# Layer 1's recurrence: states summed over a head's rows by 0/1 products in column groups, and one projection per batch

## The chip, the cores and the metric

One Trainium2 chip, one of its cores. The metric is device time in microseconds of one execution, as the median of several runs. The profile is of one further execution, which has a time of its own.

## The reference, cut to what matters

Two layers over x of 4 batches, 1024 tokens, 128 features. Layer 0 (attention with a distance bias, and a mixture of experts) is not touched. Layer 1 normalises x, runs a linear recurrence `s`, multiplies it by a gate `g = silu(ffn)` and adds the product to x. The recurrence, for 16 heads of 8 keys e and 8 values f:

```python
def step(state, inp):                      # state: B, H, E, E
    qt, kt, vt, dt = inp
    state = state * dt[..., None] + kt[..., None] * vt[:, :, None, :]
    out_t = jnp.einsum('bhe,bhef->bhf', qt, state)
    return (state, out_t)
...
y = jnp.swapaxes(ys, 0, 1).reshape(Bx, Tx, Dx)
return y @ o_w.T
```

## The kernel before

Layer 1 is `layer1`. Its 32 steps are n = 8 b + f: batch b, value column f. A step holds the state of all heads and keys for one f as 128 rows (16 heads x 8 keys) by 1024 tokens. Per step, with the profile's names:

- PE, `made_rows(n + 1)`: the values, repeated over a head's 8 key rows, into made_ps (f32 at L1713 for batch 0, bf16 at L1716 later, with 48-row weights).
- DVE, `scan(n)`: made_ps times k (L1491), then the recurrence along the tokens (L1495) into `state`, two buffers.
- POOL: `state` times q into q_state (L1592), tile `WT`, two buffers; for step n it waits until PE has used step n - 2 (`shared`).
- PE, `share(n - 2)`: each of the 8 token tiles of q_state is loaded as 128x128 weights, and o_w of this f, repeated over the keys (o_w_rep), streams through in 128 columns (L1770). It sums over keys and heads and projects at once, and s_ps gathers the 8 steps of a batch.

Around it runs a list of side jobs, `steps_of_layer1`, which gives each step its `aux` jobs: transposes, k, q, decay and v of the next batch, and the feed-forward (zt, hid at L1752 and L1753, out at L1758). Their results go through two PSUM banks (aux_ps) in turn; a job waits until the result two jobs before has been taken, by ACT (`take`) or DVE. Each engine works its own list in order. PE's order in a step is: the side jobs other than out, `made_rows(n + 1)`, out, `share(n - 2)`.

After a batch ACT copies s_ps to s (`take_share`, L1666, at the batch's end plus one step), and POOL multiplies it with the gate and adds it to x (`add_share`). For the last batch DVE does that (L1531, L1534), in halves, and SP stores each half. ACT also loads its function tables on the way (ACT_TABLE_LOAD), and L1462, L1453 are small DVE instructions of routing and normalisation.

f32 products show as two instructions each in the profile (x2), bf16 products as one.

## Time and profile before

| | |
|---|---|
| median of 3 runs | 1719.71 us (1719.32 to 1724.67) |
| profiled execution: its own time, its span | 1716.44 us, 1714.7 us |
| busy over the span: PE, DVE, ACT, POOL | 92%, 85%, 70%, 78% |
| mean granted clock of TensorE | 0.977 of 2.4 GHz |
| layer 1 in the span | from about 1467 us to the end |

The span runs from the first to the last instruction. Busy shares are means over stages with different limits. A row of the timeline or the chain begins with its start and its length in us; in a timeline, the brackets give the idle time of the engine before it and what ended that. A granted clock of 1.00 is 2.4 GHz, 0.50 is 1.2 GHz.

### The profile page before, as it was taken

What the parts mean: (1) busy time and instruction counts of PE and PEld (TensorE: products, weight loads), DVE (VectorE), ACT (ScalarE), POOL (GpSimd) and SP (SyncE); (2) the same over time, 40 slices, a digit from 0 to 9 for tenths busy, and PEclk for the clock granted to TensorE, in tenths of its full rate; (3) what the DMA queues carried; (4) which work ended last, traced back from release to release, by engine and by line L of the source; (5) the groups of instructions that cost most, each with busy time, mean ns of one, the idle gap of its engine ahead of it and who ended that gap; (6) DMA issues with size and microseconds to landing.
All of it is one profiled execution on the core that took longest, in us unless ns stands there. A gap on an engine that the chain in (4) does not pass through costs nothing. (4 is left out here: it accounts for less than half of the span.)

```text
span 1714.7 us, 41230 instructions
## 1 busy us (share of the span) xinstructions
PE 1575.2 (92%) x13088; PEld 878.3 (51%) x13088; DVE 1453.9 (85%) x3110; ACT 1193.1 (70%) x1871; POOL 1339.4 (78%) x756
## 2 busy tenths in 40 slices
PE   4879999866999999999999999999999999689988
PEld 3435655332555555555555555555555555355666
DVE  8878988996889889898898988989888897476766
ACT  6536544546888888888888888888888888444431
POOL 6676846856999999999989998998998997443445
PEclk9899999998999999999999999999999999899999
DMA  5466856769999989999999999989989999200110
GB/s 171 146 181 191 223 159 178 196 185 206 198 198 236 194 187 237 195 190 232 191 196 223 205 192 223 205 190 221 207 186 225 208 190 173 72 19 6 26 32 25
DMA packets 735176, 296.52 MB, mean 173 GB/s; under 512 B 630192, under 2 KB 697778, under 8 KB 735104
## 3 DMA queue, kind: packets, MB, share of 16 engines
q1 hardware_dynamic: 732304, 292.17, 75.7%
q0 software_dynamic: 2048, 3.15, 1.0%
q8 instruction: 27, 0.44, 0.1%
q10 hardware_dynamic: 768, 0.53, 0.1%
q14 instruction: 29, 0.24, 0.0%
HBM read 101.34 MB, written 58.85 MB: 93 GB/s over the span
## 5 line engine op out<-in xcount | busy, mean ns | idle before, releaser
L1284 POOL TENSOR_TENSOR probs_lo<-probs 128x1024 bf16<-128x1024 f32 x512 | 955.9, 1893 | 105.5 <-ACT probs L1242 86.6
L1242 ACT ACTIVATE probs<-scores,neg_max 128x1024 f32<-128x1024 f32 x512 | 586.8, 1147 | 164.7 <-DVE neg_max L1163 162.7
L1163 DVE CUSTOM_DVE_ANT_0 scores<-score_ps,bias_tab 128x1024 f32<-128x1024 f32 x512 | 607.9, 1221 | 51.8 <-issue 48.7
L1069 PE MATMUL score_ps<-x 128*128 128x512 bf16 x1024 | 308.0, 383 | 39.5 <-DVE neg_max L1163 20.2
L1108 PEld LDWEIGHTS turn_ps<-ident_bf,probs 128*128 128x128 bf16 x4096 | 250.0, 98 | 61.0 <-issue 0.8
L1108 PE MATMUL turn_ps<-ident_bf,probs 128*128 128x128 bf16 x4096 | 270.6, 219 | 0.0
L1127 PE MATMUL pv_ps<-probs_t_hi,v_hi_lo 128*64 128x512 bf16 x2048 | 257.5, 384 | 0.0
L1249 ACT COPY probs_t_hi<-turn_ps 128x1024 bf16<-128x1024 bf16 x256 | 253.6, 991 | 0.8 <-PE turn_ps L1108 0.8
L1074 PE MATMUL score_ps<-x 64*128 64x512 bf16 x1024 | 208.2, 381 | 0.0
L439 POOL TENSOR_TENSOR qk_parts<-rotated,qk_parts 128x1024 bf16<-128x1024 f32 x64 | 137.5, 2152 | 83.9 <-ACT qk_parts L872 83.5
L1179 DVE COPY probs_t_hi<-turn_ps 128x1024 bf16<-128x1024 bf16 x256 | 175.4, 685 | 1.5 <-PE turn_ps L1108 1.5
L1127 PEld LDWEIGHTS pv_ps<-probs_t_hi,v_hi_lo 128*64 128x64 bf16 x2048 | 99.8, 109 | 138.0 <-issue 72.1
L1592 POOL TENSOR_TENSOR q_state<-state,q_t 128x1024 f32<-128x1024 f32 x32 | 75.7, 2365 | 110.7 <-PE s_ps L1770 83.3
L1199 DVE SCALAR_TENSOR_TENSOR s<-pv_ps,inv_sum,s 128x128 f32 (+1 forms) x512 | 149.3, 345 | 6.2 <-PE pv_ps L1081 6.2
L1069 PEld LDWEIGHTS score_ps<-x 128*128 128x128 bf16 x1024 | 68.5, 98 | 155.4 <-DVE neg_max L1163 95.3
L1127 PE MATMUL pv_ps<-probs_t_lo,v_hi_lo 128*64 128x512 bf16 x1024 | 133.4, 382 | 0.0
L728 PE MATMUL turn_or_qk_ps<-xn_t,wqk 128*128 128x512 f32 x256 | 123.0, 605 | 7.5 <-DVE rotated L609 7.5
L1074 PEld LDWEIGHTS score_ps<-x 64*128 64x128 bf16 x1024 | 52.0, 94 | 108.9 <-issue 83.0
L1079 PE MATMUL pv_ps<-wo_of_head,out_t_hi 64*128 64x128 bf16 x512 | 93.5, 219 | 3.3 <-DVE out_t_lo L1185 2.0
L1242 ACT ACTIVATION_READ_ACCUMULATOR probs<-scores,neg_max 128x1 f32 x512 | 95.7, 187 | 0.0
L603 DVE TENSOR_TENSOR rope_cos<-turn_or_qk_ps,cos_table 128x1024 f32<-128x1024 f32 x64 | 78.0, 1219 | 17.6 <-PE turn_or_qk_ps L728 17.1
L1081 PE MATMUL pv_ps<-wo_of_head,out_t_lo 64*128 64x128 bf16 x512 | 92.2, 216 | 0.0
(234 smaller groups left out, 2199.7 us busy)
## 6 DMA issues: line engine op xcount, KB each, us to landing
x<-qk_parts SPq DMA_DIRECT2D x192, 256.0 KB, 3.3
qk_parts<-qk_parts SPq DMA_DIRECT2D x252, 128.0 KB, 2.6
v_hi_lo<-v_parts SPq DMA_DIRECT2D x64, 256.0 KB, 3.1
bias_tab<-bias_by_distance SPq DMA_DIRECT2D x64, 240.0 KB, 3.8
v_parts<-bias_tab SPq DMA_DIRECT2D x52, 256.0 KB, 2.8
probs_t_lo<-probs_lo SPq DMA_TRANSPOSE x512, 3.4
v_stacked<-v_three SPq DMA_DIRECT2D x72, 32.0 KB, 2.0
g<-in_x SPq DMA_DIRECT2D x4, 512.0 KB, 6.4
```

The source lines that it names most:

```text
L439: g.tensor_tensor(parts[n % QR][:, 2 - 2 * hi:4 - 2 * hi, :], rq[n % QR][:], parts[n % QR][:, 2 * hi:2 * hi + 2, :], ALU.subtract).then_in ...
L728: mm = pe.matmul(pp[n % 2][:, a * CH:a * CH + CH], K.wqk[:, g4, 2 * w + a, :], rows, start=True, stop=True)
L1069: pe.matmul(sp_[n % 2][:, cs], QB[s][:, q], KK[s][:, cs], start=True, stop=False)
L1074: return pe.matmul(sp_[n % 2][:, cs], (QK, QB)[c][s][rows, q], (KK, QK)[c][s][rows, cs], start=False, stop=True)
L1108: mm = pe.transpose(tp[n % 2][:, k, :], PRB[n % NP][:, k * P:k * P + P], ident16[:])
L1127: mm = pe.matmul(ov[h][groups[c]], VV[h][:, k, low_v * DH:low_v * DH + DH], src[:, r:r + 4, k, :], start=(j == 0), stop=(j == SLOTS - 1), ...
L1163: v.tensor_tensor_reduce(SB[n % 2][:], sp_[n % 2][:], TB[s][:, j:j + S], -SCALE, 3.0e38, ALU.add, ALU.min, neg_max[:, n % 16:n % 16 + 1]). ...
L1179: v.tensor_copy(PT[:, n % U, :, :], tp[n % 2][:]).then_inc(hi_dve, 1)
L1199: ins = v.scalar_tensor_tensor(out=acc, in0=ov[h][:, k, :], scalar=inv[:, i:i + 1], in1=acc, op0=ALU.mult, op1=ALU.add)
L1242: act.activation(PR[n % NP][:], SB[n % 2][:], ACT.Exp, bias=neg_max[:, m:m + 1], scale=-1.0, accum_out=row_sum[:, m:m + 1]).then_inc(exped, 1)
L1249: act.copy(PT[:, n % U, :, :], tp[n % 2][:]).then_inc(hi_act, 1)
L1284: g.tensor_tensor(LQ[n % NL][:], PR[n % NP][:], PRB[n % NP], ALU.subtract).then_inc(low_made, 1)
```

## The change

The sum over keys and the projection are separated. `sum_keys` multiplies q_state, streamed in 512 columns, with a 0/1 matrix (`HSUM`, 128x32, built on POOL by `key_sums`) that adds a head's 8 key rows. The 16 sums of step f go to rows 32 (f mod 4) + 16 (f div 4) of y_ps, so that steps f = 0 to 3 write four row groups of 32 and 4 to 7 accumulate into them. Two steps are summed at one time, at every odd step from 3 on, half by half: half 0 of both, then half 1 of both. After 8 steps ACT copies the two halves of y_ps to SBUF (`take_sums`, into the tile of s_g), and a new side job `y` per half multiplies 4 token tiles of it with o_w, now 128x128 and loaded by 8 DMAs in the order of those rows. The `y` jobs of batch b stand at step 8 (b + 1) + 3, those of the last batch behind all. ACT takes their result into s; for the last batch DVE multiplies it with the gate straight from PSUM. q_state has four buffers in place of two. `add_share` comes one step later for batch 1 (20, not 19), four later for batch 2 (28, not 25; it stands after step 28's q_state) and at 12 as before for batch 0. To make room, lora_b's f32 copy shares a buffer of the feed-forward.

```diff
+    for b in range(B - 1):
+        at[FE * (b + 1) + Y_STEP] += [("y", b, 0), ("y", b, 1)]
...
-    wv, wvc, wo = sb("v_w_rep", [P, FE, P]), sb("v_w_once", [P, FE, H]), sb("o_w_rep", [P, FE, P])
+    wv, wvc, wo = sb("v_w_rep", [P, FE, P]), sb("v_w_once", [P, FE, H]), sb("o_w_of_sums", [P, P])
+    GS, PS, NWT = 4, 2, 4
+    HSUM = sb("sum_over_keys", [P, 2, 2 * H])
+    YT = prod[:].rearrange("p t d -> p (t d)")
...
-    lbf, lb = sb("lora_b_f32", [3 * ER, F]), sb("lora_b_parts", [3 * ER, F], BF16)
+    lb = sb("lora_b_parts", [3 * ER, F], BF16)
...
-    SC, WT = sb("state", [P, 2, S]), sb("q_state", [P, 2, S])
+    SC, WT = sb("state", [P, 2, S]), sb("q_state", [P, NWT, S])
...
+    lbf = hT[1][0:3 * ER, 0, :]
-    so = ps("s1_ps", [P, BT, P])
+    yp = ps("y_ps", [P, S])
-    jobs = first + [job for step in steps for job in step]
+    last_jobs = [("y", B - 1, 0), ("y", B - 1, 1)]
+    jobs = first + [job for step in steps for job in step] + last_jobs
...
+    ADD_AT = [max(SILU_AT[b], FE * (b + 1) + Y_STEP) + 1 for b in range(B - 1)]
...
-            sp.dma_start(wv[:], io["v_w"]).then_inc(vo_in, DMA)
-            sp.dma_start(wo[:], io["o_w"]).then_inc(vo_in, DMA)
+            sp.dma_start(wv[:], io["v_w"]).then_inc(v_in, DMA)
...
+            for f in range(FE):
+                r = 2 * H * (f % GS) + H * (f // GS)
+                sp.dma_start(wo[r:r + H, :], io["o_w"].rearrange("(h e) f m -> h e f m", e=FE)[:, 0, f, :]).then_inc(o_in, DMA)
...
-            v.wait_ge(shared, N)
-            for c, t in enumerate(last):
-                ins = v.tensor_tensor(S1[:, t:t + 4, :], so[:, 4 * c:4 * c + 4, :], Y[:, t:t + 4, :], ALU.mult)
-            ch.link(ins)
-            for t in last:
+            for job, t in zip(last_jobs, last):
+                v.wait_ge(aux_made, place[job] + 1)
+                ch.link(v.tensor_tensor(S1[:, t:t + 4, :], bank(job)[:].rearrange("p (t d) -> p t d", d=D), Y[:, t:t + 4, :], ALU.mult))
                 v.tensor_tensor(X1[:, t:t + 4, :], X1[:, t:t + 4, :], S1[:, t:t + 4, :], ALU.add).then_inc(x2_ready, 1)
...
+                g.memset(HSUM[:], 0.0).then_inc(sum_made, 1)
+                g.wait_ge(sum_made, 1)
+                for s in range(2):
+                    g.memset(HSUM[:, s, H * s:H * s + H], 1.0).then_inc(sum_made, 1)
+                for s in range(2):
+                    own_cols = HSUM[:, s, H * s:H * s + H]
+                    g.wait_ge(sum_made, 3 + 2 * s)
+                    g.affine_select(out=own_cols, in_=own_cols, compare_op=ALU.is_ge, fill=0.0, base=0,
+                                    pattern=[[-FE, H]], channel_multiplier=1).then_inc(sum_made, 1)
+                    g.wait_ge(sum_made, 4 + 2 * s)
+                    g.affine_select(out=own_cols, in_=own_cols, compare_op=ALU.is_ge, fill=0.0, base=FE - 1,
+                                    pattern=[[FE, H]], channel_multiplier=-1).then_inc(sum_made, 1)
...
+                g.wait_ge(by_act, act_nth["y", b, 1])
...
-                if n >= 2:
-                    g.wait_ge(shared, n - 1)
+                if n >= NWT:
+                    g.wait_ge(shared, (n - NWT) // PS * PS + PS)
-                g.tensor_tensor(WT[:, n % 2, :], SC[:, n % 2, :], QT[:, b % 2, :], ALU.mult).then_inc(weighed, 1)
+                g.tensor_tensor(WT[:, n % NWT, :], SC[:, n % 2, :], QT[:, b % 2, :], ALU.mult).then_inc(weighed, 1)
+                if n == 1:
+                    key_sums()
...
-                if n - 1 in SILU_AT[:B - 1]:
-                    add_share(SILU_AT.index(n - 1))
+                if n in ADD_AT:
+                    add_share(ADD_AT.index(n))
...
+                elif kind == "y":
+                    act.wait_ge(joined, B + 1)
+                    t = b * BT + 4 * c
+                    ins = act.copy(S1[:, t:t + 4, :], src[:].rearrange("p (t d) -> p t d", d=D))
...
-            def take_share(b):
+            def take_sums(b):
                 act.wait_ge(shared, FE * (b + 1))
-                act.wait_ge(joined, B + 1)
-                act.copy(S1[:, rows(b), :], so[:]).then_inc(s1_out, 1)
+                if b >= 1:
+                    act.wait_ge(aux_made, place["y", b - 1, 1] + 1)
+                for c in range(2):
+                    act.copy(YT[:, half(c)], yp[:, half(c)]).then_inc(y_out, 1)
...
+            take_sums(B - 1)
...
+                elif kind == "y":
+                    pe.wait_ge(y_out, 2 * b + c + 1)
+                    if b == 0:
+                        pe.wait_ge(o_in, FE * DMA)
+                    for t in range(4):
+                        mm = pe.matmul(dst[:, t * P:t * P + P], YT[:, (4 * c + t) * P:(4 * c + t + 1) * P], wo[:],
+                                       start=True, stop=True)
...
-            def share(n):
-                b, f = n // FE, n % FE
-                pe.wait_ge(weighed, n + 1)
-                if f == 0 and b >= 1:
-                    pe.wait_ge(s1_out, b)
-                for t in range(BT):
-                    mm = pe.matmul(so[:, t, :], WT[:, n % 2, t * P:t * P + P], wo[:, f, :],
-                                   start=(f == 0 and t % 4 == 0), stop=(f == FE - 1), skip_group_check=True)
-                mm.then_inc(shared, 1)
+            def sum_keys(n0, count):
+                b, s = n0 // FE, n0 % FE // GS
+                pe.wait_ge(weighed, n0 + count)
+                if n0 == 0:
+                    pe.wait_ge(sum_made, 7)
+                if s == 0 and b >= 1:
+                    pe.wait_ge(y_out, 2 * b)
+                for c in range(2):
+                    for n in range(n0, n0 + count):
+                        at = slice(2 * H * (n % GS), 2 * H * (n % GS) + 2 * H)
+                        mm = pe.matmul(yp[at, half(c)], HSUM[:, s, :], WT[:, n % NWT, half(c)],
+                                       start=(s == 0), stop=(s == 1), skip_group_check=True)
+                mm.then_inc(shared, count)
...
-                if n >= 2:
-                    share(n - 2)
-            share(N - 2)
-            share(N - 1)
+                if n >= PS + 1 and (n - PS - 1) % PS == 0:
+                    sum_keys(n - PS - 1, PS)
+            sum_keys(N - PS, PS)
+            for job in last_jobs:
+                aux(job)
```

## Rows read from the trace of the kernel before

**Rows 1.** The page's first line.

```profile
span 1714.7 us, 41230 instructions
```

**Rows 2.** Windows of layer 1: stretch, its length, busy time of each engine, granted clock.

```profile
1525.00:1571.00 46.00, 44.35 (x247) 29.18 (x248) 26.57 (x43) 18.37 (x33) 17.04 (x8) 1.00 0.06 14
1571.00:1580.00 9.00, 6.89 (x28) 3.06 (x26) 8.86 (x7) 8.85 (x11) 5.43 (x4) 0.97 0.00 0
1580.00:1624.00 44.00, 43.23 (x239) 28.70 (x239) 30.16 (x33) 17.62 (x31) 21.52 (x11) 0.93 0.13 31
...
1658.00:1701.00 43.00, 42.48 (x266) 31.84 (x267) 32.09 (x25) 10.10 (x14) 21.10 (x9) 0.92 0.05 14
```

The columns are PE, PEld, DVE, ACT and POOL (instructions in brackets), then the clock, DMA share and GB/s.

**Rows 3.** Groups by line from 1380 us: busy us, mean ns, idle before.

```profile
L1592 POOL TENSOR_TENSOR q_state<-state,q_t 128x1024 f32<-128x1024 f32 x32 | 75.7, 2365 | 110.7 <-PE s_ps L1770 83.3 <-DVE state L1495 19.5 <-ACT q_t L1643 5.4
L1495 DVE TENSOR_TENSOR_SCAN state<-lam,made_ps 128x1024 f32<-128x1024 f32 x32 | 73.2, 2287 | 1.1
L1770 PE MATMUL s_ps<-o_w_rep,q_state 128*128 128x128 f32 x512 | 66.5, 285 | 1.0 <-POOL q_state L1592 1.0
...
L1491 DVE TENSOR_TENSOR made_ps<-made_ps,k_t 128x1024 f32<-128x1024 f32 x32 | 39.1, 1223 | 19.6 <-PE made_ps L1716 12.1 <-PE made_ps L1713 7.2
```

**Rows 4.** The chain that ended last, from 1556 us: start, us, what.

```profile
1556.07 0.22 PE aux_ps L1753
...
1557.90 1.98 PE s_ps L1770 x16
...
1568.08 1.79 PE s_ps L1770 x16
1569.87 0.88 PE aux_ps L1761 x2
```

**Rows 5.** Windows of line L1770 alone: PE, PEld, clock.

```profile
1525.00:1571.00 46.00, 11.90 (x96) 11.34 (x96) 1.00 0.06 14
1580.00:1624.00 44.00, 13.42 (x96) 12.49 (x96) 0.93 0.13 31
1666.20:1694.60 28.40, 13.95 (x112) 12.89 (x112) 1.00 0.07 19
```

**Rows 6.** Timeline of PE in layer 0, products with 64-column weights.

```profile
1304.29 1.49 PE L1127 MATMUL pv_ps<-probs_t_lo,v_hi_lo 128*64 128x512 bf16 x12
```

**Rows 7.** Single lines in layer 1: least, median and greatest duration in ns.

```profile
L1643 ACT COPY q_t<-aux_ps x8: 562/585/586, 1490.4 to 1648.7; 128x512 f32<-128x512 f32 x8
...
L1453 DVE TENSOR_SCALAR ln_minus_mean<-ln_mean_var x4: 170/741/1495, 1470.3 to 1571.1; 128x8 f32<-128x8 f32 x4
...
L1462 DVE TENSOR_TENSOR z_rows<-z_rows,cols x4: 224/226/2024, 1491.6 to 1645.3; 128x64 f32<-128x64 f32 x4
```

**Rows 8.** Timeline: PE after an idle time at 1658, and the end.

```profile
1658.52 1.06 PE L1749 MATMUL aux_ps<-ident,z_masked 128*96 128x128 f32 x4 [2.99 <-DVE z_masked L1477]
...
1696.31 3.84 PE L1758 MATMUL aux_ps<-wo_t,fhid 128*128 128x128 f32 x32
...
1702.08 4.68 POOL L1592 TENSOR_TENSOR q_state<-state,q_t 128x1024 f32<-128x1024 f32 x2 [4.82 <-PE s_ps L1770]
...
1706.82 2.05 PE L1770 MATMUL s_ps<-o_w_rep,q_state 128*128 128x128 f32 x16 [0.28 <-POOL q_state L1592]
1708.98 1.29 DVE L1531 TENSOR_TENSOR s<-s_ps,g 128x512 f32<-128x512 f32 x2 [4.64 <-PE s_ps L1770]
1710.30 1.29 DVE L1534 TENSOR_TENSOR x<-x,s 128x512 f32<-128x512 f32 x2
```

**Rows 9.** Windows after that idle time and at the end, columns as rows 2.

```profile
1658.50:1666.10 7.60, 7.58 (x38) 6.39 (x39) 3.99 (x3) 1.86 (x2) 0.00 (x0) 0.59 0.01 2
1704.00:1710.00 6.00, 4.10 (x32) 3.72 (x32) 1.36 (x3) 0.00 (x0) 2.76 (x2) 1.00 0.00 0
```

**Rows 10.** Timeline of POOL in the first steps.

```profile
1495.10 3.12 POOL L1562 TENSOR_SCALAR_AFFINE_SELECT head_rows_f<-head_rows_f 128x128 f32<-128x128 f32 x6 [0.16 <-POOL head_rows_f L1559]
...
1507.44 2.34 POOL L1592 TENSOR_TENSOR q_state<-state,q_t 128x1024 f32<-128x1024 f32 x1 [6.55 <-PE s_ps L1770]
```

More of the change, by code:

```diff
@@ L1291, in _ @@
             run(g, step)
+Y_STEP = 3
 def steps_of_layer1():
@@ L1325, in layer1 @@
     x_in = K.x_in
-    w_in, vo_in, wz_in, fin_in = sem("rw_in"), sem("vo_in"), sem("wz_in"), sem("fin_in")
+    w_in, v_in, o_in, wz_in, fin_in = sem("rw_in"), sem("v_w_in"), sem("o_w_in"), sem("wz_in"), sem("fin_in")
     base_ready, half_ready, iota_ready, sel_made = sem("base_ready"), sem("half1_ready"), sem("iota1_ready"), sem("sel_made")
@@ L1331, in layer1 @@
     made, kv_ready, scanned, weighed, shared = sem("made"), sem("kv_ready"), sem("scanned"), sem("weighed"), sem("shared")
-    s1_out, max_sub, exp_ready, zm_ready, lb_ready = sem("s1_out"), sem("max1_sub"), sem("exp1_ready"), sem("zm_ready"), sem("lb_ready")
+    y_out, sum_made, max_sub, exp_ready, zm_ready, lb_ready = sem("y_out"), sem("sum_made"), sem("max1_sub"), sem("exp1_ready"), sem("zm_ready"), sem("lb_ready")
     v_mid, v_lo, vp_in = sem("v1_mid"), sem("v1_lo"), [sem(f"vp_in{s}") for s in range(2)]
@@ L1365, in layer1 @@
     first, steps = steps_of_layer1()
-    jobs = first + [job for step in steps for job in step]
+    last_jobs = [("y", B - 1, 0), ("y", B - 1, 1)]
+    jobs = first + [job for step in steps for job in step] + last_jobs
     place = {job: a for a, job in enumerate(jobs)}
     step_of = {job: n for n, step in enumerate(steps) for job in step}
-    act_takes = [job for job in jobs if job[0] != "out"]
+    act_takes = [job for job in jobs if job[0] != "out" and job not in last_jobs]
     dve_takes = [job for job in jobs if job[0] in ("v", "zt", "out")]
@@ L1480, in split_lora @@
                 v.wait_ge(fin_in, 7 * DMA)
-                ch.link(v.tensor_copy(lb[:], lbf[:]))
+                ch.link(v.tensor_copy(lb[:], lbf))
                 v.tensor_tensor(lb[ER:2 * ER, :], lbf[ER:2 * ER, :], lb[ER:2 * ER, :], ALU.subtract).then_inc(lb_ready, 1)
@@ L1565, in head_rows, with key_sums @@
                 g.tensor_copy(SEL[:], sel32[:]).then_inc(sel_made, 1)
+            def key_sums():
+                g.memset(HSUM[:], 0.0).then_inc(sum_made, 1)
[10 more added lines that the diff above has]
+                                    pattern=[[FE, H]], channel_multiplier=-1).then_inc(sum_made, 1)
             def v_low(b, c):
@@ L1573, in add_share @@
             def add_share(b):
-                g.wait_ge(s1_out, b + 1)
+                g.wait_ge(by_act, act_nth["y", b, 1])
                 g.wait_ge(gated, b + 1)
@@ L1674, in _ @@
                 take(job)
-            act.wait_ge(vo_in, 2 * DMA)
+            act.wait_ge(v_in, DMA)
             act.copy(wvc[:], wv[:].rearrange("p f (h e) -> p f h e", e=FE)[:, :, :, 0]).then_inc(base_ready, 1)
@@ L1686, in _ @@
                 if n % FE == 1 and n >= FE:
-                    take_share(n // FE - 1)
+                    take_sums(n // FE - 1)
                 if n - 1 in GATE_AT:
@@ L1776, in _ @@
                 aux(job)
-            pe.wait_ge(vo_in, 2 * DMA)
+            pe.wait_ge(v_in, DMA)
             pe.wait_ge(wz_in, 2 * DMA)
```

## The prediction, made before the change was run

> **What bounds the kernel now.** I read the page first: it names score and softmax work, which the change does not touch; layer 1 is only the last 248 us of the 1714.7 [rows 1]. So I read the windows of layer 1 by stretch [rows 2]. The reader is to see three stretches in which PE is busy nearly throughout (44.35 of 46, 43.23 of 44, 42.48 of 43 us) while DVE, ACT and POOL are not, and a 9 us stretch between the first two in which ACT is busy 8.85 of 9. The groups by line [rows 3] give a step's fixed work: DVE 1223 + 2287 ns, POOL 2365 ns, and on PE the 16 passes of L1770. POOL's L1592 loses 83.3 us waiting for L1770, but idle time of POOL costs only where somebody waits for POOL.
>
> Last the chain of waits [rows 4], because it says which of these 16-pass groups (I call one a share) set the time. A share takes 1.79 us on it after L1758, which uses the array in the same shape, and 1.98 us after L1716, whose weights are 48x128: 0.19 us for the change of shape. The windows of L1770 alone [rows 5] say how much share each PE stretch holds, 16 instructions to a share: six in 11.90 us, six in 13.42 (one of them on a slow clock), seven in 13.95. On the chain each is about 0.1 us shorter than this busy time, which counts its modelled end too. All lie on the chain but one of the first six, beside ACT's xn. So the path holds 5/6 x 11.9 - 0.5 = 9.4, 13.4 - 0.6 = 12.8 and 13.95 - 0.7 = 13.3 us of share.
>
> **What the change does to PE.** A share is 8 f32 products of 128 columns, two passes each. The new sum of a step is 2 f32 products of 512 columns, again two passes each: the same 2048 columns streamed. A pass of 512 f32 columns costs 0.88 / 2 = 0.43 us on the chain (L1761 at 1569.87 [rows 4]). Four passes one after the other are 1.72 us a step: nothing is won by arithmetic. What can be won is that two steps write different 32-row groups of the bank and so use different column groups of the array at one time. No f32 row shows that. The nearest is L1127 [rows 6]: 12 bf16 products on 64-column weights, alternating between two groups, all in 1.49 us, whereas one 512-column bf16 pass alone takes 0.22 us of the chain (L1753), which would be 2.64 us. Two do run at once there.
>
> The order here is not A B A B, though. Each f32 product is two passes on its own group, so the queue reads A A B B A A B B. If products start in order, the second A waits for the first, and only the second A and the first B, then the second B and the next A, overlap: 8 passes in 5 slots, 5 x 0.43 = 2.15 us. Bounds for a pair of steps: 8 slots, 3.44 us (no overlap), and 4 slots, 1.72 us (perfect). I take 2.15, by L1127's overlap and the order. To it come two changes of shape, 0.35 us in all (0.19 each by rows 4, a little less where the neighbour is alike): 2.5 us a pair.
>
> Sums are issued on odd steps. The first PE stretch trades its five shares for two sums: 9.4 to 5.0, -4.4. The second trades six for three: 12.8 to 7.5, -5.3. The third trades seven for four: 13.3 to 10.0, -3.3. Step 19's share, on the chain near 1634, becomes a sum: +0.5. Six even steps that lose a share leave the 0.19 of L1716's shape to the next product: +1.1. Together **-11.4 us**.
>
> **The projection.** Per batch 8 f32 products of 128 columns, 16 passes: as much PE as one share, 1.79 us. Those of batches 0, 1 and 2 go to steps 11, 19 and 27. Step 27 is in the third stretch. At step 19 they stand ahead of the product that DVE has been waiting for. Step 11 falls into the stretch where ACT is full [rows 2], and ACT there gets two more copies of 0.58 us (L1643's median 585 ns [rows 7]) and waits for PE between. I charge each in full: 3 x 1.8 = **+5.4 us**. Between 0 (hidden in PE's gaps) and 2.5 each are the bounds.
>
> **The end.** Now POOL's last L1592 ends at 1706.8, PE's last share takes 2.05, DVE multiplies both halves in 1.29 and adds the first in 0.65; the second add ends 4.8 us after POOL [rows 8]. New: pair sum, ACT copies half 0 (0.58), PE projects it, DVE multiplies and adds; half 1 follows. Besides, POOL's q_state 30 no longer waits for PE, so PE has nothing between the sum of 28 and 29 and POOL's end: 6.6 us after the last L1758, less 2.5, leaves 4.1 us idle. The trace shows what that does: after 2.99 us of idle at 1658.52 the granted clock of the next 7.6 us was 0.59 [rows 8, 9], most of it at the 1.2 GHz level, whereas 1704 to 1710 ran at 1.00. So I take this tail at 1.2 GHz: sum 5 x 0.86 + 0.4 = 4.7, ACT 0.7, first projection 1.9, second done 1.6 later, then a multiply and an add, 1.4: 10.3 us, against 4.8: **+5.5 us**. At full clock it is 2.5 + 0.7 + 1.0 + 0.9 + 1.4 = 6.5 (a little more, as DVE's four pieces need 2.6 after the first projection): +2.3. Those are the bounds.
>
> **POOL and DVE.** With four buffers q_state starts when its scan ends. Small DVE instructions stretch while POOL's 2.35 us ones run: L1462 has a median of 226 ns and a maximum of 2024, L1453 170 to 1495 [rows 7]. The two worst on the chain, near 1508 and 1645, come from POOL work that PE held up; earlier POOL work should free about 1.5 us each. **-3 us**, bounds 0 and -5, and +3 if POOL's new times hit others.
>
> **At nothing.** The 0/1 matrix on POOL: seven instructions on tiles smaller than those of L1562, whose six took 3.12 us [rows 10]; they lie in POOL's 6.55 us of idle ahead of its third q_state, of which some 4 are left where that waits for its scan alone, and the matrix is first read a step later. Without that cover they would delay that q_state by at most 3 us. Eight o_w loads on SP stand behind the other loads and ahead of the v_stacked ones, which wait for v_lo, made by POOL after that q_state (1509.8 at the earliest): free, and first read in step 11. The smaller o_w, the shared lora_b buffer and ACT's two half copies in place of a whole one (PE has other work then): nothing.
>
> **Sum.** -11.4 + 5.4 + 5.5 - 3 = -3.5 us against the profiled execution's 1716.44. That execution is 0.2% under the median of the runs, 1719.71; the same difference from the median is 1716.2. **Predicted 1716 us**: less PE work, mostly paid back.
>
> **Rivals.** *The column groups do not overlap in f32* (0.20). A pair then costs 3.44 + 0.35 = 3.8 us, 1.3 more on each of ten sums on the path, less what ACT and DVE hide, and 2.6 more in a tail at the low clock: +13, so 1729. It is plain which side this ends on. L1127 speaks against it, its being bf16 leaves it open. It decides from a price of 2.8 us a pair, at which the sum above is zero over ten pairs and the tail, and by 3.3 us it is slower than 0.3%.
>
> *Full overlap* (0.15): 4 slots, 10 x 0.43 = -4.3, and a tail at full clock, -3.2: 1708.5. L1127's two at a time speak for it, the order A A B B here against it. The Trainium skill, "TensorEngine Tiling (Array Packing)", Theoretical Speedup, allows a gain of up to the number of tiles, so twice for two steps: an estimate of 1.72 us a pair, this case. The Trainium skill, "TensorE: Matmul & The Clock Gate", Part 3 (The mechanism), has products start and end strictly in order, which would give 2.15 and the sum above. No row of before shows the f32 case.
>
> *PE's gain runs off the path* (0.15): between PE stretches ACT is full (8.85 of 9 us) and DVE has 27 to 32 us of work in each PE stretch [rows 2]; if of the 11.4 only 4 count, the sum is +4: 1723.6. For it speaks that DVE's step of 3.5 us and its extras are never far off; against it, DVE's busy time in the third stretch (32 of 43 us). Here a batch goes from one copy of 1024 columns out of PSUM to four of 512, 0.58 us each [rows 7]. The Trainium skill, "TensorEngine Tiling (Array Packing)", PSUM Bottleneck, warns that tiling speeds TensorE but not these copies.
>
> **Numbers.** The forecast has 0.50, spread about 5 us either way by the tail's bounds (3.2), the projection's and POOL's. Its own range is 1711 to 1721. 0.3% (5.2 us) is about what a measurement of this kernel can tell from no change. The forecast lies within it, and falls beyond it on the fast side in four of ten: 0.20; full overlap adds 0.14, off-path 0.01: faster 0.35. Slower: 0.17 from no overlap, 0.05 from off-path, 0.03 from the forecast: 0.25. Same: 0.40. The range to hold 8 in 10: 1707 (full overlap) to 1730 (no overlap).
>
> **What would show it.** Eight passes of the pair sum on the chain in about 2.2 us plus 0.35 (3.4 is the first rival, 1.7 the second). PE's busy time for sums and projections together some 47 us against 66.5 [rows 3]. POOL's 83.3 us of waiting on PE mostly gone. A granted clock near 0.5 between POOL's last q_state and the last add, and that tail near 10 us. L1462 and L1453 with smaller maxima. The prediction is wrong if PE's stretches do not get shorter by about 4 us each, or if the clock falls elsewhere because PE, now lighter, idles over 2 us more often.

## The result, and the profile after

The changed kernel takes 1728.2 us in the median of 8 runs, the kernel before 1720.1 in the median of 8 beside them: ratio 1.0039, 95% interval 1.0024 to 1.0055. It is slower; 1716 was forecast, a little faster. The profiled execution of after has a span of 1721.9 us.

Layer 1 can be cut out of a trace: from the issue of its first load, q_w, to the end of the span. Before, then after (start, duration, queue):

```profile
1467.93 0.34 SPq L1398 DMA_DIRECT2D q_w<-in_q_w  x1
```

```profile
1470.21 0.34 SPq L1409 DMA_DIRECT2D q_w<-in_q_w  x1
```

That is 246.8 us before and 251.7 after, **+4.9**. The rest of the difference lies ahead of q_w, where nothing is edited and one execution differs from the next by up to 10 us (the last section). So the tables below go by layer 1. One window over nearly all of it, before and after (columns as in [rows 2]):

```profile
1490.00:1712.70 222.70, 203.02 (x1107) 133.52 (x1106) 157.31 (x182) 86.73 (x133) 107.33 (x58) 0.96 0.08 19
```

```profile
1490.00:1719.90 229.90, 192.57 (x804) 96.14 (x803) 156.37 (x184) 93.57 (x151) 108.75 (x65) 0.91 0.08 19
```

PE is busy 10.5 us less, and the granted clock is 0.91 in place of 0.96. The length times what is missing of the clock, 222.7 x 0.04 and 229.9 x 0.09, makes 8.9 us before and 20.7 after. I call this the slow-clock share. It is not all time lost, as an idle or hidden PE loses none. Groups by line of after, the answer to [rows 3]:

```profile
L1618 POOL TENSOR_TENSOR q_state<-state,q_t 128x1024 f32<-128x1024 f32 x32 | 75.6, 2363 | 109.4 <-DVE state L1508 103.8 <-ACT q_t L1671 5.7
L1508 DVE TENSOR_TENSOR_SCAN state<-lam,made_ps 128x1024 f32<-128x1024 f32 x32 | 73.2, 2287 | 1.1
L1504 DVE TENSOR_TENSOR made_ps<-made_ps,k_t 128x1024 f32<-128x1024 f32 x32 | 39.1, 1223 | 23.4 <-PE made_ps L1751 15.9 <-PE made_ps L1748 7.3
L1816 PE MATMUL y_ps<-q_state,sum_over_keys 128*32 128x512 f32 x128 | 32.3, 627 | 4.8 <-POOL q_state L1618 4.8
...
L1786 PE MATMUL aux_ps<-o_w_of_sums,s_g 128*128 128x128 f32 x64 | 11.0, 338 | 6.2 <-DVE z_t_parts L1519 4.3 <-ACT lam L1667 1.2 <-ACT s_g L1700 0.8
```

POOL no longer waits for PE, and sums and projections take 43.3 us of PE where the shares took 66.5. But DVE waits for made_ps 23.4 us in place of 19.6. What that cost, and where, is seen from the starts of the scans, counted from q_w, less the same of before (us; "end" is the whole layer):

| kernel | 7 | 11 | 13 | 19 | 20 | 27 | 28 | 31 | end |
|---|---|---|---|---|---|---|---|---|---|
| after | -1.3 | -5.2 | -4.4 | -6.7 | -3.1 | -5.3 | +1.9 | +0.4 | +4.9 |
| projection first | -1.3 | -5.2 | -3.0 | -5.6 | -1.9 | -3.2 | -4.5 | -6.0 | -1.5 |
| direct end | -0.6 | -4.5 | -3.7 | -7.7 | -2.9 | -4.4 | +1.6 | +0.1 | -0.1 |
| short sums | +0.4 | -0.5 | +1.7 | +1.7 | +5.6 | +3.3 | +9.1 | +7.3 | +8.6 |
| before, three buffers | -0.8 | -2.8 | -0.7 | +0.8 | +0.8 | -3.4 | -3.5 | -3.5 | -3.5 |
| after, with fillers | -1.3 | -3.6 | -2.8 | -6.8 | -3.2 | -7.5 | -1.2 | -2.7 | -1.1 |
| all edits | -1.4 | -5.3 | -4.7 | -6.9 | -3.2 | -7.5 | -8.9 | -10.4 | -10.5 |

After is 6.7 us ahead at scan 19. It gives back 3.6 in the step to 20, 7.2 in the step to 28 and 4.5 behind scan 31. At two of these places a projection stands, in steps 19 and 27; the third is the end. PE, DVE and POOL of after at these places, in order of time, and three windows:

```profile
1633.37 1.23 DVE L1504 TENSOR_TENSOR made_ps<-made_ps,k_t 128x1024 f32<-128x1024 f32 x1 [9.41 <-PE made_ps L1751]
...
1673.98 1.06 PE L1786 MATMUL aux_ps<-o_w_of_sums,s_g 128*128 128x128 f32 x8
1679.29 2.08 PE L1786 MATMUL aux_ps<-o_w_of_sums,s_g 128*128 128x128 f32 x8 [4.26 <-DVE z_t_parts L1519]
1681.30 1.03 PE L1751 MATMUL made_ps<-v_stacked,head_rows 48*128 48x512 bf16 x2
1682.26 6.64 PE L1800 MATMUL aux_ps<-wo_t,fhid 128*128 128x128 f32 x32
1688.94 0.69 DVE L1522 TENSOR_TENSOR g<-aux_ps,wo_b 128x512 f32<-128x512 f32 x1 [9.70 <-PE aux_ps L1800]
...
1707.13 2.34 POOL L1618 TENSOR_TENSOR q_state<-state,q_t 128x1024 f32<-128x1024 f32 x1 [2.12 <-DVE state L1508]
1709.52 3.63 PE L1816 MATMUL y_ps<-q_state,sum_over_keys 128*32 128x512 f32 x8 [4.82 <-POOL q_state L1618]
1713.92 3.75 PE L1786 MATMUL aux_ps<-o_w_of_sums,s_g 128*128 128x128 f32 x16 [0.78 <-ACT s_g L1700]
...
1718.43 0.69 DVE L1545 TENSOR_TENSOR x<-x,s 128x512 f32<-128x512 f32 x1
```

```profile
1623.90:1629.10 5.20, 4.80 (x7) 1.65 (x8) 0.06 (x1) 3.36 (x5) 3.45 (x2) 0.50 0.03 6
...
1679.20:1688.80 9.60, 9.51 (x42) 8.36 (x42) 0.04 (x1) 0.58 (x1) 1.75 (x1) 0.53 0.01 2
...
1709.50:1717.70 8.20, 7.38 (x24) 4.04 (x24) 1.39 (x2) 1.07 (x2) 0.00 (x0) 0.50 0.00 0
```

At step 27 the second projection wants the PSUM bank that zt 7 has just been put into. DVE takes zt 7 only behind scan 27 (L1519), so PE stands 4.26 us. The 32 products of L1800 that follow run at half clock, 6.64 us where [rows 8] have 3.84: 2.8 more. DVE takes the result of L1800 ahead of scan 28 and waits for both, 9.70 us in all (L1522 at 1688.94). In before it waited 2.45 us at that place, which is the whole difference of the step:

```profile
1684.75 0.69 DVE L1509 TENSOR_TENSOR g<-aux_ps,wo_b 128x512 f32<-128x512 f32 x1 [2.45 <-PE aux_ps L1758]
```

Ahead of scan 20 the products run at half clock too (0.50 from 1623.9), the projections follow, and DVE waits 9.41 us for its rows (L1504 at 1633.37), where before had 5.84:

```profile
1634.22 1.23 DVE L1491 TENSOR_TENSOR made_ps<-made_ps,k_t 128x1024 f32<-128x1024 f32 x1 [5.84 <-PE made_ps L1716]
```

The end goes from POOL's last state, done at 1709.47, to the last add, done at 1719.12: 9.65 us against the 4.8 of before, at a granted clock of 0.50 (half speed, 1.2 GHz).

The chain that ended last, which names at each moment the work that the end waited for, is another one than before. Added up by engine over layer 1, before has 143 us of PE on it, 34 of ACT, 30 of DVE, 10 of POOL and 19 of "issue" (no wait that the profile shows). After has 72 of PE, 27 of ACT, 65 of DVE, 25 of POOL and 52 of issue, of which 35 lie within scans. The chain is inferred, and "issue" is what it could not resolve; but even with all of that put down to PE, PE's part would fall from 143 to 124. Some of its pieces in the second stretch, before, then after (start, us, what):

```profile
1589.71 3.77 PE aux_ps L1758 x32
1593.47 1.79 PE s_ps L1770 x16
```

```profile
1584.26 2.35 POOL x L1605
1586.61 2.33 POOL q_state L1618
1588.94 1.23 DVE made_ps L1504
...
1592.60 2.40 DVE route L1482
...
1596.88 1.15 DVE made_ps L1504
```

### The profile page after: what moved, and what is told of

It is laid out like the page before. It is cut to its first block and busy times, and to the rows that moved or that the text cites. A ratio compares the mean times of both kernels' runs of the same rounds, so it can differ in the third digit from the quotient of the medians.

```text
span 1721.9 us, 40472 instructions
## 1 busy us (share of the span) xinstructions
PE 1546.1 (90%) x12609; PEld 842.1 (49%) x12768; DVE 1450.4 (84%) x3110; ACT 1197.3 (70%) x1882; POOL 1340.5 (78%) x763
## 5 line engine op out<-in xcount | busy, mean ns | idle before, releaser
L1069 PE MATMUL score_ps<-x 128*128 128x512 bf16 x865 | 272.7, 382 | 59.5 <-DVE neg_max L1163 27.2
L1079 PE MATMUL pv_ps<-wo_of_head,out_t_hi 64*128 64x128 bf16 x512 | 93.4, 219 | 3.3 <-DVE out_t_lo L1185 2.0
L1080 PE MATMUL pv_ps<-wo_of_head,out_t_hi 64*128 64x128 bf16 x512 | 92.0, 216 | 0.0
```

The costliest lines, as they stand in the source:

```text
L1069: pe.matmul(sp_[n % 2][:, cs], QB[s][:, q], KK[s][:, cs], start=True, stop=False)
```

## The experiments

A ratio is to the kernel before, run on the same chip, with its 95% interval; after has 1.0039 (1.0024 to 1.0055). Experiments 7, 8, 9 and 12 have one execution each and no ratio. Layer 1 is that of the profiled execution: 246.8 before, 251.7 after.

**1. Projection first.** The two products of a projection go ahead of the other jobs of their step.

```diff
-        at[FE * (b + 1) + Y_STEP] += [("y", b, 0), ("y", b, 1)]
+        n = FE * (b + 1) + Y_STEP
+        at[n] = [("y", b, 0), ("y", b, 1)] + at[n]
```

> The two projection jobs of a batch stand first in their step's list instead of last; all else as changed. Theory A (a blocked bank): in step 27 the second projection job waits 4.26 us for the PSUM bank of zt 7, which DVE empties only behind its scan; PE's clock then falls, and the step costs 7.3 us more than before. With the jobs first their banks are those of hid 6, which ACT empties at once: no PE idle over 1 us there, L1800 at 3.84 us again instead of 6.64, the kernel some 7 us faster than the changed one, 0.3 to 0.5%. Theory B (the path belongs to DVE and ACT by then, PE's wait is slack): the stall goes, the time stays within 2 us of the changed kernel's.

Ratio 1.0022 (1.0002 to 1.0042), layer 1 245.3, 6.4 less than after. Step 27 of this kernel on PE, with no wait and at full speed:

```profile
1675.08 2.05 PE L1787 MATMUL aux_ps<-o_w_of_sums,s_g 128*128 128x128 f32 x16
...
1678.03 3.84 PE L1801 MATMUL aux_ps<-wo_t,fhid 128*128 128x128 f32 x32
```

The bank was the cause of the wait. The step from scan 27 to 28 costs some 6 to 7 us more than before in each of the seven kernels with four buffers and the old order (after, 2, 3, 5, 7, 9 and 13), and about 1.4 less than before in the five with the projection first (1, 6, 11, 12 and 14). The end stays as it was (sum 3.63, projection 3.75). Of the 0.3 to 0.5% expected the ratios show 0.2, with intervals that overlap. The same edit made to kernel 5 gives kernel 6, 1.0014 to 0.9975 on one chip, with intervals that do not meet.

**2. One column group.** Both steps of a pair write the same 32 rows, one with each of the two 0/1 matrices; the rows of o_w are loaded in the matching order.

```diff
...
-                        at = slice(2 * H * (n % GS), 2 * H * (n % GS) + 2 * H)
+                        s = n % 2
+                        at = slice(2 * H * (n % FE // 2), 2 * H * (n % FE // 2) + 2 * H)
...
```

> The two steps of a sum write the same 32 rows (the second adds its 16 sums to the other half of them) instead of two row groups, so they share one column group of the array; same products, same bytes. If the changed kernel's 1.84 us for 8 passes comes from two column groups at work at one time, a pair now takes 8 passes one after the other, 3.4 to 3.6 us, PE's busy time in this line about doubles (32 to 60 us by the same reckoning), and the kernel is 5 to 15 us slower than the changed one. If a 32-column f32 pass is simply cheaper than a 128-column one, the pair stays at 1.8 to 1.9 us and the time is the same.

Ratio 1.0095 (1.0075 to 1.0115), layer 1 259.8. The sums' group, against 32.3 in after:

```profile
L1817 PE MATMUL y_ps<-q_state,sum_over_keys 128*32 128x512 f32 x128 | 57.9, 595 | 3.1 <-POOL q_state L1618 3.1
```

3.6 us a pair without the second group (57.9 / 16), 2.0 with it (32.3 / 16): the overlap is real in f32. One thing more: PE has 25.6 us more of sums here, and layer 1 is longer than after's by 8.1 only, at a mean clock of 0.96.

**3. Fillers before the last sum.** Five products of 512 f32 columns, whose result is thrown away.

```diff
+            pe.wait_ge(scanned, N - 1)
+            for i in range(5):
+                pe.matmul(pj[0][:, half(0)], wi[:, 0:P], XNT[:, 0:CH], start=True, stop=True)
             sum_keys(N - PS, PS)
```

> Five extra f32 products of 512 columns (4.3 us), whose result nobody reads, are put on PE between the sum of steps 28 and 29 and the last sum; all else as changed. Theory A for the end: of the 4.9 us by which the stretch from POOL's last q_state to the last add is longer, most is the 1.2 GHz level, as PE idles 4.8 us ahead of it. With the filler the granted clock there is 1.00, the last sum 1.9 us instead of 3.63, the projections 2.0 instead of 3.75, the stretch 6.4 us instead of 9.65, and the kernel 3 us (0.2%) faster than the changed one. Rival: the stretch is set by the copies and DVE's pieces; it gets under 1 us shorter.

Ratio 1.0038 (1.0022 to 1.0054), layer 1 249.1. The end on PE:

```profile
1703.95 4.56 PE L1842 MATMUL made_ps<-xn_t,wi 128*128 128x512 f32 x10
1708.84 1.91 PE L1816 MATMUL y_ps<-q_state,sum_over_keys 128*32 128x512 f32 x8 [0.34 <-POOL q_state L1618]
1711.53 2.02 PE L1786 MATMUL aux_ps<-o_w_of_sums,s_g 128*128 128x128 f32 x16 [0.78 <-ACT s_g L1700]
```

3.63 and 3.75 became 1.91 and 2.02. Up to scan 31 all starts are those of after within 0.2 us, and what follows costs 2.1 us more than before in place of 4.5, so 2.4 us of the end are the clock. That is seen in the trace alone: the ratio, which also holds the first stage, is that of after.

**4. Two buffers** for q_state in place of four (`NWT = 2`).

> q_state has two buffers again instead of four; all else as changed. The prediction gave the four buffers 3 us, since POOL's work comes earlier and leaves DVE's small instructions alone. By that the kernel gets 2 to 4 us slower than the changed one, and POOL's waiting on PE comes back. Rival: the collisions of POOL and DVE only move (in the changed kernel L1482 still takes 2.39 us twice and L1502 2.49 once), so the buffers are worth nothing, and the time is within 1.5 us either way.

Ratio 1.0191 (1.0169 to 1.0212), layer 1 281.4. Both expectations missed (2 to 4 us, or none; it is 29.7 longer than after). From the rows of POOL's q_state (us, times): what POOL waited for, and who waited for it:

```profile
  PE y_ps L1816: 122.2, 14
...
  DVE state L1508: 26.0, 11
```

POOL waits 122 us for pair sums, and now DVE waits for POOL 11 times. A pair sum frees two buffers at once, and late; with only two, POOL stands still until then.

**5. Direct end.** Steps 30 and 31 go straight into y, behind the projection of steps 24 to 29; their o_w rows lie in free space of wv, and DVE's last multiplications wait for all of it.

```diff
...
-            sum_keys(N - PS, PS)
             for job in last_jobs:
                 aux(job)
+            share_last(N - 2)
+            share_last(N - 1)
```

> Steps 30 and 31 of the last batch are no longer summed over keys: each is projected by 8 products of its own straight into the banks of y, behind the projection of steps 24 to 29, as every step of the kernel before was; the rows of o_w for them are loaded into space of wv that is free by then. All else stays. Theory (of the 4.9 us that layer 1 became longer, the end alone is about that much, because POOL's last state is followed by a chain of sum, copy, projection that must run one after the other, and on a slow clock): from POOL's last state to the last add about 4.8 to 5.1 us in place of 9.65, nothing else moves, layer 1 about 247 in place of 251.7. Rival one (only the clock costs there): as with the filler products, 249, and the share still takes over 3 us. Rival two (the saving is eaten, as the projection of steps 24 to 29 now stands ahead of the last share and waits for ACT's copies): 250 or more, with PE idle behind POOL's end.

Ratio 1.0014 (0.9997 to 1.0032), layer 1 246.7. The end behind scan 31 costs what it did before (+0.1 to -0.1). PE's last products, at full speed:

```profile
1714.11 2.05 PE L1829 MATMUL aux_ps<-v_w_rep,q_state 128*128 128x128 f32 x16 [0.24 <-POOL q_state L1622]
```

**6. Both, 1 and 5.**

> Both edits together: the two products of a batch's projection go ahead of the other jobs of their step, and steps 30 and 31 of the last batch are projected directly. Theory (two losses, independent of each other, at step 27 and at the end): the gains add, layer 1 about 240.7 (245.3 less 4.6), 6 us below before, so a time of about 1714 to 1718 and faster by 0.2 to 0.35%. Rival (the end is fed by the same slack, and with the earlier scan 31 POOL's last state meets PE still at other work): layer 1 at 243 to 245, no faster than before by what can be told. What the first stage adds without an edit in it (2 to 5 us in the runs so far) may hide a part of either.

Ratio 0.9975 (0.9957 to 0.9992), layer 1 239.6. The gains add (251.7 less 6.4 less 5.0 is 240.3). This is faster than the kernel before, and its interval and that of after do not meet, so the two places, step 27 and the end, do cost what made the change slower.

**7. Four groups.** Each pair's products are issued a second time into the other two row groups.

> Each pair's products are issued twice, the second time into the other two 32-row groups of the bank, so the sums that are read hold what they should not: the rows of the other head are added. 16 passes a pair in place of 8. If the array runs products on all four column groups at a time: about 1.9 us a pair as before, and a total of L1816's busy time near 32 us. If two at a time is what it can do, or if the moving data's way in is what is shared: 3.5 to 3.7 us, as with both steps in one group, total near 58, and layer 1 some 8 us longer.

One execution, layer 1 254.8, 3.1 more than after (1.5 of them already at scan 0, ahead of any sum). The first pair sum; L1820 are the added products:

```profile
1519.33 0.62 PE L1816 MATMUL y_ps<-q_state,sum_over_keys 128*32 128x512 f32 x2
1519.34 0.62 PE L1820 MATMUL y_ps<-q_state,sum_over_keys 128*32 128x512 f32 x2
...
1520.65 0.60 PE L1820 MATMUL y_ps<-q_state,sum_over_keys 128*32 128x512 f32 x2
1521.18 1.12 PE L1773 MATMUL aux_ps<-cs_hidden,cs_w_rep 32*128 32x512 f32 x2
```

16 passes in 1.85 us, as 8 before: four groups run at once. The busy time of each of the two lines is 32.3 us in total, what L1816 has in after.

**8. Projection a step later** (`Y_STEP = 4`).

> The projections go to steps 12, 20 and 28 in place of 11, 19 and 27. Theory (step 27's stall is the second product waiting for the bank that zt 7 holds until DVE has scanned 27): that stall vanishes, scan 28 starts some 5 to 7 us earlier relative to layer 1's start than in the changed kernel, and where the projection comes to stand beside another product of the same kind (step 20) a like wait appears there, 2 to 4 us. Rival (the stall is the projection's own 16 passes and the slow clock, whatever the place): scan 29 starts as late as before the edit, within 1 us. End unchanged at about 9.6 us by either.

One execution, layer 1 248.7. The wait for the bank of zt 7 is gone, and scan 28 starts 3.3 us earlier than in after, less than the 5 to 7 expected. PE now waits 6.33 us for z_masked ahead of zt 6, with half clock behind it. And the step to 20 still loses 2.6 of its 3.6, though no projection stands ahead of scan 20 any more:

```profile
1638.04 1.23 DVE L1504 TENSOR_TENSOR made_ps<-made_ps,k_t 128x1024 f32<-128x1024 f32 x1 [8.44 <-PE made_ps L1751]
```

There PE waits twice for ACT (1.49 and 1.50 us, k_t and lam) and runs the feed-forward's products behind the second wait at half clock.

**9. Short sums.** Batches 1 to 3 sum 16 columns in place of 512.

```diff
+                        w = slice(c * CH, c * CH + (CH if b == 0 else 16))
-                        mm = pe.matmul(yp[at, half(c)], HSUM[:, s, :], WT[:, n % NWT, half(c)],
+                        mm = pe.matmul(yp[at, w], HSUM[:, s, :], WT[:, n % NWT, w],
```

> The changed kernel with the sums of batches 1, 2 and 3 cut from 512 to 16 columns (what is projected there is not the sum, but for a few columns). Twelve pair sums of 1.84 us, 22 us of PE work, shrink to little more than their starts; all else stays. Theory (the sums that remain lie mostly on the path, as the prediction put them, ten pairs of sixteen): scan 31 starts 10 to 16 us earlier relative to layer 1's start, and the end loses some 3 more, as its sum is gone: layer 1 about 234 to 240. Rival (what PE gained ran off the path, and other engines or the waits of the projections set the end): scan 31 moves by less than 4 us, layer 1 at 245 or above. A third possibility, that the granted clock falls more often as PE idles more, would show as the same products taking up to twice as long.

One execution, layer 1 255.3. The whole-layer window:

```profile
1494.66:1728.00 233.34, 187.68 (x802) 98.38 (x801) 157.19 (x183) 93.37 (x150) 108.59 (x65) 0.85 0.08 19
```

The theory fell. Up to scan 11, where no sum is cut yet, this execution is 4.7 us behind after (the spread between executions, last section). From scan 11 to 31 it takes 7.8 more than before, after 5.6: without some 17 us of sums it is slower by 2.2 there, and only the end is 3.2 shorter. The slow-clock share is 233.3 x 0.15 = 35 us, and PE is idle for 45.7 us, against 20.7 and 37.3 in after. So the third possibility is seen, and the rival too (no gain, layer 1 above 245): this execution does not tell them apart.

**10. The kernel before with three buffers.**

```diff
...
-                if n >= 2:
-                    g.wait_ge(shared, n - 1)
+                if n >= 3:
+                    g.wait_ge(shared, n - 2)
...
```

> The kernel before with a third buffer for q_state, POOL's wait moved back by one step accordingly, and the room for it made as the change makes it (the f32 lora_b shares a buffer of fhid); nothing of the sums. By the prediction's term for POOL and DVE (3 us from starting POOL's products when their scan ends): layer 1 about 1.5 to 3 us shorter than the 246.8 of before, and POOL's wait for PE mostly gone. Rival (the collisions of POOL and DVE only move): layer 1 within 1 us of 246.8. What the runs of changed kernels showed besides, a first stage some 3 to 4 us longer in the median though nothing in it was edited: if it comes from how memory is laid out, it can show here too (time up by 3 us more than layer 1's change); if it comes from something else in the change, time moves as layer 1 does.

Ratio 0.9952 (0.9935 to 0.9969), layer 1 243.3, 3.5 less than before. The line that was L1462 in [rows 7], with its greatest duration of 2024 ns, is now:

```profile
L1463 DVE TENSOR_TENSOR z_rows<-z_rows,cols x4: 224/224/226, 1496.7 to 1651.3; 128x64 f32<-128x64 f32 x4
```

Not every collision is gone: L1470, whose counterpart before (L1469) stays under 0.23 us, takes 2.39 us twice here. For this kernel three microseconds was the right size, and they are to be had without the sums. Its time falls by more than layer 1 does; the longer first stage that the changed kernels mostly had is not seen here.

**11. and 12. Fillers in the layer**, on kernel 6: five products before zt 6's wait; then also two before hid 0's.

```diff
...
                 elif kind == "zt":
+                    if b == 6:
+                        for i in range(5):
+                            pe.matmul(dst[:], wi[:, 0:P], XNT[:, 0:CH], start=True, stop=True)
                     pe.wait_ge(zm_ready, b // 2 + 1)
...
```

> The kernel with both edits (projection first in its step, last two steps direct), and one edit more: ahead of the product zt 6, while PE waits 5.2 us for DVE's z_masked, it runs five f32 products of 512 columns whose result is thrown away (4.3 us at full clock). They take nothing away and make nothing the kernel needs. Theory (a part of what PE was spared is lost again because PE, idle for longer, is granted half its clock for the products that follow): the products behind zt 6 run at full speed (the 32 of out in 3.84 us, where they took 5.49), scan 24 and all behind it start about 2 us earlier, layer 1 about 237.5 in place of 239.6. Rival (idle time and the slow clock are both only signs of DVE and POOL being late): the products may be faster, but scan 24 moves by less than 0.5 us and layer 1 stays at 239 to 240.5.

Ratio 0.9947 (0.9924 to 0.9970), layer 1 239.5. At the place itself:

```profile
1659.88 4.46 PE L1796 MATMUL aux_ps<-xn_t,wi 128*128 128x512 f32 x10
1665.13 0.64 PE L1799 MATMUL aux_ps<-ident,z_masked 128*96 128x128 f32 x4 [0.79 <-DVE z_masked L1495]
...
1666.23 3.84 PE L1808 MATMUL aux_ps<-wo_t,fhid 128*128 128x128 f32 x32
```

3.84 where kernel 6 had 5.49, and from scan 23 to 24 it gains 2.8 us (kernel 6: 0.4). But an out near 1618, far ahead of the edit, ran slow in this execution, so that the layer is as long as kernel 6's. The ratio is 0.3% lower than that of kernel 6, with intervals that overlap.

> As the run with fillers ahead of zt 6, and two more such products ahead of hid 0, where PE waits 2.3 us for DVE's z_t_parts near 55 us of layer 1 and is granted half its clock for some 3 us after. Theory: the slow stretch at 55 to 58 us goes, scan 8 starts 0.5 to 1.5 us earlier. Rival: at that place the products only delay hid 0 by what they take beyond the wait (up to 1 us at the slow clock they start in), and scan 8 is 0 to 1 us later.

One execution: layer 1 237.6. Scan 8 starts 0.7 us earlier than in kernel 11, but when it does in after, which has no products in that place. So what these two are worth is not shown.

**13. After with fillers only**: those of 3, at zt 6 and at hid 0, and nothing else.

> The changed kernel with nothing moved and nothing taken away: only products whose result is thrown away are added where PE waits for other engines, two ahead of hid 0, five ahead of zt 6 and five ahead of the last sum. Theory (the slow clock is a cause of its own, not a sign of late inputs): layer 1 is shorter by what the single runs gave, 2.6 at the end, 2 to 3 at zt 6, 0 to 1 at hid 0, so 245 to 247 in place of 251.7, about as long as before; the ratio near 1.000 and below the changed kernel's 1.0039. Rival (what PE idles is moved into another wait, above all the 4.3 us at step 27 for the bank of zt 7): 249 as with the end's fillers alone, ratio 1.002 to 1.004.

Ratio 1.0017 (1.0004 to 1.0030), layer 1 245.7: **6.0 us shorter for 12 products more**. The window:

```profile
1490.00:1713.60 223.60, 196.47 (x825) 94.58 (x824) 156.16 (x183) 93.34 (x150) 108.71 (x65) 0.95 0.08 19
```

PE is busy 3.9 us more than in after, at 0.95. Of the 6.0, 3.1 are there at scan 31 and 2.9 come in the end; the wait at step 27 is unmoved (4.26). The ratio is 0.2% lower than that of after, with intervals that overlap; it lies between the theory (near 1.000) and the rival (1.002 to 1.004).

**14. All edits** (1, 5, and the fillers at zt 6 and hid 0), timed.

> The version with both edits and the fillers at zt 6 and hid 0 (layer 1 of 237.6 in its one look), timed against before. Theory: the edits' gains hold over many runs, 0.5 to 0.6% under before, a little under the version without the filler at hid 0 (0.9947). Rival (that one look was a lucky execution, since the slow clock comes at some places in one execution and not in the next): 0.3 to 0.5% under before, layer 1 between 237.6 and 241.

Ratio 0.9957 (0.9939 to 0.9975), layer 1 236.3, 15.4 less than after. Over 214.3 us of it PE is busy 192.0 us, as long as in after, at a clock of 0.96 in place of 0.91. The ratio is the rival's (0.3 to 0.5% under before); layer 1 is shorter than the 237.6 of kernel 12. With kernel 11 and the three buffers of 10 it is the fastest here; their intervals overlap.

## Why the prediction was wrong

**The first step that failed is the projection**: three at 1.8 us, +5.4, with 0 and 2.5 each as bounds. The one of step 27 cost 7.2 us. A projection was priced as 16 passes in a queue. It is a job like the others, in one of two PSUM banks that jobs take in turn, and a job starts only when the result two jobs before it, in the same bank, has been read. At step 27 the reader is DVE, in its own order behind a scan: 4.26 us of waiting, and 2.8 more at half clock behind it. Experiment 1 takes that wait away by order alone. The steps from 11 to 13 and from 19 to 20 cost 0.8 and 3.6 us, but how much of that is the projection's is not shown: experiment 8 keeps 2.6 of the 3.6 without one.

**The second is that PE's gain was counted in full as gain of the path.** The sums of a pair were priced too dear, 2.5 us. They take 1.84 on the path, four slots, the rival of full overlap as far as this step goes. The Trainium skill, "TensorEngine Tiling (Array Packing)", Theoretical Speedup, allows a gain of up to the number of tiles. Experiments 2 and 7 agree for two and four groups (57.9 us became 32.3, and 16 passes took the time of 8). The Trainium skill, "TensorE: Matmul & The Clock Gate", Part 3 (The mechanism), has products start strictly in order. The five slots came from such an order; the rows here differ (last section), and they decide. At 1.84 the ten pairs would have made PE's gain and POOL's -21.0 in place of -14.4, and the whole sum -10.1. What is left of that gain when the 0.8, 3.6 and 7.2 and the end's 4.5 are taken from the measured +4.9 is -11.2. So about 9.8 us of it never reached the path (estimates, from the table). That -11.2 is near -14.4 is luck: a price too high met a gain that was counted too high.

This is the third rival, and the chain speaks for it, though not with the engine it named first: PE's part falls from 143 us to 72, ACT's does not grow, and DVE and POOL take over. Experiment 2 points the same way, as 25.6 us more of sums made layer 1 only 8.1 longer, and so does experiment 9, less work and no gain. No run changes this part alone, so it is argued and not shown.

**What the sum did not hold**: the granted clock inside the layer. I put the 1.2 GHz level into the end alone and named the rest only as what would make the prediction wrong. It did: PE, lighter, waits longer for others (37.3 us idle in the long window, 19.7 before), and products behind such a wait often run at half clock. That this is a cause and not only a sign of late inputs is shown at the places themselves by experiments 3, 11 and 13, in which only discarded work is added; in the ratios it is too small to be sure of. In experiment 13 it makes 3.1 us up to scan 31. How the rest of the 9.8 divides between the clock and the work of DVE and POOL is open.

**POOL and DVE**, -3: the lines named did get shorter, to at most 226 ns (L1475, before L1462) and 733 ns (L1466, before L1453). But another line now meets POOL's products, and it lies on the chain; before, its counterpart L1469 stays under 0.23 us:

```profile
L1482 DVE TENSOR_TENSOR route<-route,iota x4: 226/1304/2393, 1512.0 to 1651.8; 128x64 f32<-128x64 f32 x4
```

So the collisions moved in part. Experiment 10 puts the buffers at -3.5 in the kernel before; what they are worth in the changed kernel no run shows.

**The end** was priced at +5.5 and cost 4.5 behind scan 31: right in place, in its clock (0.50) and in size. Experiment 3 shows 2.4 of it to be the clock. The 2.1 that stay are the chain of sum, copy and projection, which experiment 5 removes; the prediction had +2.3 for it at full clock.

**The sum**: -11.2 + 11.6 + 4.5 = +4.9, where I had -3.5. Of the 8.4 between them 5.4 are step 27, 0.8 the steps of the other two projections, 3.2 the smaller gain, and -1.0 the end.

## What to carry to other kernels

Price a new product by the bank or buffer it waits for and by who gives that back, not by its passes alone. Where PE is lightened and then waits, look at the granted clock of what follows: work taken off PE can come back as half speed, and a few discarded products in a wait gave 6.0 us of layer 1 here, and an order that leaves no wait 6.4. Follow the chain that ended last before and after: where it leaves the engine that was relieved, the rest of the saving may be lost, as it seems to be here. Time the parts of a change alone: a third buffer by itself did more than the change it came with.

## What the runs showed of the hardware that was not expected

**Products start ahead of older ones.** PE of after: L1816 is a pair sum into the upper two row groups, L1770 a product of a later job into rows 0 to 31.

```profile
1557.14 0.62 PE L1816 MATMUL y_ps<-q_state,sum_over_keys 128*32 128x512 f32 x2
1557.17 0.62 PE L1770 MATMUL aux_ps<-xn_t,cs_w 128*32 128x512 f32 x1
1557.59 0.60 PE L1816 MATMUL y_ps<-q_state,sum_over_keys 128*32 128x512 f32 x2
1557.62 0.59 PE L1770 MATMUL aux_ps<-xn_t,cs_w 128*32 128x512 f32 x1
1558.02 1.03 PE L1816 MATMUL y_ps<-q_state,sum_over_keys 128*32 128x512 f32 x4
```

The later job starts with the first two of the sum's eight passes, not behind the last.

**The same idle time, another clock.** In kernel 6 an out behind 2.69 us of idle took 3.84 us; in kernel 11, ahead of its edit and behind 2.68, it took 6.76:

```profile
1618.94 3.84 PE L1805 MATMUL aux_ps<-wo_t,fhid 128*128 128x128 f32 x32 [2.69 <-DVE v_rest L1521]
```

```profile
1618.09 6.76 PE L1808 MATMUL aux_ps<-wo_t,fhid 128*128 128x128 f32 x32 [2.68 <-DVE v_rest L1521]
```

And up to scan 11 the kernel of experiment 9 is the same program as after, yet 4.7 us behind. So a layer's length in one trace is sure to some 5 us; single steps, which repeat from kernel to kernel, are surer. **The first stage** spreads more: kernels 12 and 14 are the same program, and q_w was issued at 1466.86 us in one execution and 1476.73 in the other, the window from 300 to 420 us having a clock of 0.91 and 0.86. Why most changed programs have a median 3 to 6 us longer than layer 1 alone accounts for, and those of experiments 4, 10 and 11 not, stays open.
